# One transformer layer with 16 experts: weight splits of the expert loop taken from a table that a scan fills, and ScalarE's copy of results put behind the rounding of the turned product

**Profiler page.** How to read it: one execution, slowest core, us unless ns; L and a number is a source line. 1 busy time by engine, 2 the same in 40 slices (tenths; PEclk the granted TensorE clock), 3 DMA queues, 4 the chain that set the end, 5 groups by cost and what they waited for, 6 DMA issues and landing times.

```text
span 693.1 us, 12581 instructions
## 1 busy us (share of the span) xinstructions
PE 552.3 (80%) x2965; PEld 394.9 (57%) x2966; DVE 400.4 (58%) x829; ACT 272.6 (39%) x501; POOL 229.6 (33%) x335
## 2 busy tenths in 40 slices
PE   4688989888967886988777796279999899899930
PEld 3454556555433564666555475157777667677720
DVE  5547666666532478687668867744535455623225
ACT  3225343434322245344244323044545545633313
POOL 0102332333121023332125555414444344544322
PEclk9658999999777579697999898689999999999975
DMA  7022465235537396904201134757867677755666
GB/s 251 5 66 90 138 226 203 92 126 211 210 122 281 122 324 238 364 17 166 92 1 64 66 143 176 250 203 186 196 117 186 180 190 192 190 107 99 120 160 234
DMA packets 50518, 110.99 MB, mean 160 GB/s; under 512 B 7474, under 2 KB 9140, under 8 KB 48820
## 3 DMA queue, kind: packets, MB, share of 16 engines
q1 hardware_dynamic: 40724, 72.83, 30.3%
q0 software_dynamic: 9760, 37.75, 21.7%
HBM read 44.22 MB, written 66.08 MB: 159 GB/s over the span
## 4 chain that ended last, share of the span: by engine, by line
PE 56%; DVE 11%; issue 9%; DMA 9%; ACT 6%; POOL 6%; SPq 1%; ACTq 1%; DVEq 1%; POOLq 0%
PE pair L467 9%; PE pair L469 7%; PE pair L468 7%; POOL dispatched L1822 3%; PE qkv_ps L467 3%; DMA w_raw<-in_experts 2%; PE pair L698 2%; PE qkv_ps L469 2%; PE qkv_ps L468 2%; PE pair L878 2%; DVE neg_max L984 2%; PE out_a L467 2%; DMA qT<-maxT 2%; PE pair L545 2%; PE pair L519 2%
## 5 line engine op out<-in xcount | busy, mean ns | idle before, releaser
L1871 POOL DMA_INDIRECT sums<-y_sb,slot_rows x38 | 62.6, 1646 | 61.9 <-ACT y_sb L1713 48.0
L467 PE MATMUL pair<-w_lo,xsT_hi 128*128 (+1 forms) x160 | 67.5, 422 | 5.1 <-DVE xsT_lo L1411 4.6
L1761 POOL TENSOR_SCALAR_AFFINE_SELECT probs<-probs 128x1024 f32<-128x1024 f32 x32 | 35.0, 1092 | 104.2 <-ACT probs L1510 104.2
L469 PE MATMUL pair<-w_hi,xsT_hi 128*128 (+1 forms) x160 | 63.5, 397 | 0.0
L468 PE MATMUL pair<-w_hi,xsT_lo 128*128 (+1 forms) x160 | 63.0, 394 | 0.0
L1787 POOL TENSOR_TENSOR xprob<-xprob,xrec 128x512 f32<-128x512 f32 x32 | 33.4, 1047 | 85.0 <-DVE xrec L1128 84.9
L984 DVE TENSOR_REDUCE neg_max<-pair 128x8 f32<-128x1024 f32 x32 | 39.1, 1222 | 35.9 <-PE pair L523 35.9
L1346 DVE TENSOR_TENSOR w_lo<-w_raw,w_hi (+1 forms) x72 | 45.1, 684 | 11.4 <-ACT w_hi L1644 11.2
L1424 DVE TENSOR_TENSOR zT_lo<-pair,zT_hi 128x256 fp32r<-128x256 f32 x39 | 16.6, 424 | 55.8 <-ACT zT_hi L1706 55.8
L1510 ACT ACTIVATE probs<-pair 128x1024 f32<-128x1024 f32 x32 | 32.9, 1030 | 33.8 <-PE pair L545 33.6
L1418 DVE TENSOR_TENSOR z<-silu_g,pair 128x256 f32<-128x256 f32 x39 | 16.3, 419 | 45.9 <-ACT silu_g L1700 45.9
(11 more groups left out here) (330 smaller groups left out, 1419.6 us busy)
## 6 DMA issues: line engine op xcount, KB each, us to landing
dispatched<-blank SPq DMA_DIRECT2D x145, 272.0 KB, 3.5
w_raw<-in_experts POOLq DMA_DIRECT2D x11, 1536.0 KB, 8.1
xs_in<-dispatched SPq DMA_DIRECT2D x41, 272.0 KB, 3.6
x<-sums SPq DMA_DIRECT2D x16, 256.0 KB, 5.7
sums<-blank SPq DMA_DIRECT2D x10, 256.0 KB
xT<-in_xT SPq DMA_DIRECT2D x8, 256.0 KB, 3.7
x_in<-in_x SPq DMA_DIRECT2D x8, 256.0 KB, 3.0
ctxT<-in_ctxT SPq DMA_DIRECT2D x8, 256.0 KB, 2.9
```

What stands on the lines that cost most here:

```text
L467: pe.matmul(out, stat_hi, mov_lo, start=start, stop=False)
L469: return pe.matmul(out, stat_hi, mov_hi, start=False, stop=stop)
L1761: pool.affine_select(out=pr, in_=pr, pattern=[[0, 2 * REP], [1, 128]], compare_op=ALU.is_ge, fill=0.0, base=0, channel_multiplier=-1).then ...
L1871: pool.indirect_dma_start(acc_dram[q], bass.IndirectOffsetOnAxis(ap=slot_rows[q][:, 0:1], axis=0), y_sb[q][:], None, compute_op=ALU.add).t ...
```

**Old kernel.**

| what | value |
|---|---|
| device time, median of 3 runs | 689.23 us (686.1 to 691.01) |
| the profiled execution, its own time | 695.11 us |
| its span in the trace | 693.1 us, mean granted clock 0.871 |
| TensorE busy over the span | 552.3 us (80%) |
| VectorE, ScalarE, GpSimd busy | 400.4, 272.6, 229.6 us |
| first and last product of the expert loop | 453.9 and 663.8 us |
| VectorE's last write of the tables before the loop | starts at 439.54 us, takes 0.74 |
| one of the small operations of the tables (128x1) | 0.15 to 0.17 us, the next starts 0.19 to 0.20 us later |
| the last scatter of rows to DRAM lands | 444.14 us |
| first xs_in of the loop lands | 450.95 us |
| the last result copy, ScalarE | starts at 661.09 us |

**Computes.**

```python
scores = jax.nn.sigmoid(x @ gate_w.T) + bias
topk_w, topk_idx = jax.lax.top_k(scores, TOPK)          # TOPK = 4 of 16
topk_w = topk_w / (jnp.sum(topk_w, axis=-1, keepdims=True) + 1e-20)
cw = jnp.sum(jax.nn.one_hot(topk_idx, E, dtype=x.dtype) * topk_w[..., None], axis=1)
g = jnp.einsum('th,eih->eti', x, Wg)
u = jnp.einsum('th,eih->eti', x, Wu)
z = jax.nn.silu(g) * u
zw = z * cw.T[:, :, None]
out = jnp.einsum('eti,ehi->th', zw, Wd)
out = out + jax.nn.silu(x @ Sg.T) * (x @ Su.T) @ Sd.T
```

**Modification.** The tables get other contents for the splits, and one more row. Two new columns bound, for each slot, how many half experts (parts of three chunks) should have been split: at most those of experts whose slots came two steps ago plus three, at least those of the expert of the slot two steps on. A scan over the 64 slots, with minimum and maximum, turns them into a running count that grows by one part in a step where the bounds let it. The words of the table give the number of the part, and ScalarE and VectorE do that part, and the next as well if the count grew by two, with chunk and buffer worked out in registers. Besides, ScalarE's copy of slot t-1's results, which stood ahead of its rounding of the turned z of slot t, stands behind it.

```diff
@@ slot_tables
-                link(dve.tensor_scalar(work[:, 0:1], work[:, 1:2], 1.0, None, ALU.is_equal))
                 link(dve.tensor_scalar(work[:, 1:2], work[:, 1:2], 0.0, None, ALU.is_equal))
-                link(dve.tensor_scalar(passed[:], slots_to[:], slot_no[:, 0:1], 1.0, ALU.subtract, ALU.is_equal))
-                link(dve.tensor_tensor(passed[:], passed[:], in_use[:], ALU.mult))
-                link(dve.tensor_reduce(work[:, 2:3], passed[:], AX.X, ALU.add))
-                link(dve.scalar_tensor_tensor(out=work[:, 0:1], in0=work[:, 1:2], scalar=work[:, 2:3], in1=work[:, 0:1], op0=ALU.mult, op1=ALU.add))
-                link(dve.scalar_tensor_tensor(out=work[:, 2:3], in0=column(0), scalar=1.0, in1=last_used[:], op0=ALU.add, op1=ALU.is_lt))
                 link(dve.tensor_copy(work[:, 4:5], work[:, 1:2]))
-                link(dve.tensor_tensor(col[:, 9:10], work[:, 0:1], work[:, 2:3], ALU.mult))
-                link(dve.tensor_tensor(work[:, 1:2], work[:, 1:2], work[:, 2:3], ALU.mult))
+                for i, shift, most in ((3, -2.0, SETS - 1.0), (9, 2.0, 0.0)):
+                    link(dve.tensor_scalar(work[:, 2:3], slot_no[:], shift, None, ALU.add))
+                    link(dve.tensor_scalar(passed[:], slots_to[:], work[:, 2:3], None, ALU.is_le))
+                    total(work[:, 2:3], in_use)
+                    link(dve.scalar_tensor_tensor(out=work[:, 2:3], in0=work[:, 2:3], scalar=most, in1=last_used[:], op0=ALU.add, op1=ALU.min))
+                    link(dve.tensor_scalar(work[:, 2:3], work[:, 2:3], 2.0, 2.0, ALU.mult, ALU.add))
+                    link(dve.tensor_tensor(column(i), work[:, 2:3], slot_no[:], ALU.subtract))
+                link(dve.tensor_copy(column(10), slot_no[:]))
...
-                link(dve.tensor_scalar(work[:, 3:4], column(1), float(SETS - 2), -float(SETS), ALU.is_ge, ALU.mult))
-                link(dve.scalar_tensor_tensor(out=work[:, 2:3], in0=column(1), scalar=2.0, in1=work[:, 3:4], op0=ALU.add, op1=ALU.add))
-
-                link(dve.scalar_tensor_tensor(out=work[:, 3:4], in0=column(0), scalar=4.0, in1=work[:, 2:3], op0=ALU.mult, op1=ALU.add))
-                link(dve.scalar_tensor_tensor(out=column(9), in0=work[:, 3:4], scalar=4.0, in1=column(9), op0=ALU.add, op1=ALU.mult))
-                link(dve.scalar_tensor_tensor(out=column(3), in0=work[:, 3:4], scalar=4.0, in1=work[:, 1:2], op0=ALU.add, op1=ALU.mult))
...
+                link(dve.memset(paced[:], 2.0 * 2 + 1))
+                link(dve.tensor_copy(ahead_by[:], row(9)))
+                link(dve.tensor_tensor_scan(paced[:, 1:], row(3), ahead_by[:], 2.0 * 2 + 1, ALU.min, ALU.max))
+                link(dve.tensor_tensor(ahead_by[:], paced[:, 1:], paced[:, 0:NT], ALU.subtract))
+                link(dve.scalar_tensor_tensor(out=part_no[:], in0=paced[:, 0:NT], scalar=-1.0, in1=row(10), op0=ALU.add, op1=ALU.add))
+                for i in (0, 1):
+                    link(dve.scalar_tensor_tensor(out=words[:, i], in0=ahead_by[:], scalar=float(i), in1=part_no[:], op0=ALU.is_ge, op1=ALU.mult))
...
-                dve.tensor_copy(tab[:, 1:], qkv_ps[0:1, NT:COLS * NT].rearrange("o (i t) -> o i t", t=NT)).then_inc(tables_ready, 1)
+                link(dve.tensor_copy(tab[:, 1:], qkv_ps[0:1, NT:COLS * NT].rearrange("o (i t) -> o i t", t=NT)))
+                dve.tensor_copy(tab[:, 3], words[:, 0])
+                dve.tensor_copy(tab[:, 9], words[:, 1]).then_inc(tables_ready, 1)
@@ ScalarE (VectorE's next_part_low is alike, with a wait for each rounded chunk and the subtraction)
-            def next_expert_high(t, word, chunks):
+            def next_part_high(word, more):
 
                 with act.If(word > 0):
-                    k, buf = (word >> 2) - 1, (word % 4).with_bounds(min_val=0, max_val=SETS - 1)
-                    act.wait_ge(w_in, k * 16 + 64)
-                    split_high(buf, w_hi_ready, chunks)
+                    part = word + more
+                    buf = ((part >> 1) % 4).with_bounds(min_val=0, max_val=SETS - 1)
+                    act.wait_ge(w_in, (part >> 1) * 16 + 32)
+                    for i in range(PART):
+                        c = ((part % 2) * PART + i).with_bounds(min_val=0, max_val=WCH - 1)
+                        hi, raw = (w[:, bass.ds(buf, 1), bass.ds(c, 1)].rearrange("k o c n -> k (o c n)") for w in (w_hi, w_raw))
+                        act.copy(hi, raw).then_inc(w_hi_ready, 1)
...
-                early = act.value_load(tab[0:1, 3, bass.ds(t, 1)], min_val=0, max_val=4 * NE)
-                late = act.value_load(tab[0:1, 9, bass.ds(t, 1)], min_val=0, max_val=4 * NE)
+                one = act.value_load(tab[0:1, 3, bass.ds(t, 1)], min_val=0, max_val=2 * NE)
+                two = act.value_load(tab[0:1, 9, bass.ds(t, 1)], min_val=0, max_val=2 * NE)
+                slot_z_high(t)
                 if not isinstance(t, int) or t > 0:
                     y_copy(t - 1, 1 - q)
-                slot_z_high(t)
-                next_expert_high(t, early, EARLY)
-                next_expert_high(t, late, LATE)
+                next_part_high(one, 0)
+                next_part_high(two, 1)
```

More of the change, by code:

```diff
@@ L59 @@
 SETS = 4
-COLS = 10
+COLS = 11
 HB = B // 2
 WCH = KC + FC
-EARLY, LATE = range(WCH // 2), range(WCH // 2, WCH)
+PART = WCH // 2
 EPS = 1e-5
@@ L204, in program @@
         work = sb("work", [128, 8]); col = sb("col", [128, COLS])
-        tab_f = sb("tab_f", [1, NT + 1]); tab = sb("tab", [1, COLS, NT], I32);
+        tab_f = sb("tab_f", [1, NT + 1]); paced = sb("paced", [1, NT + 1]); ahead_by = sb("ahead_by", [1, NT]); part_no = sb("part_no", [1, NT]); words = sb("words", [1, 2, NT]); tab = sb("tab", [1, COLS, NT], I32);
         stored_f = sb("stored_f", [1, 2]); stored = sb("stored", [1, 2], I32)
@@ L1332, in slot_tables, with row @@
                 dve.tensor_copy(stored[:], stored_f[:])
+                def row(i):
+                    return qkv_ps[0:1, NT * i:NT * (i + 1)]
+                link(dve.memset(paced[:], 2.0 * 2 + 1))
[5 more added lines that the diff above has]
+                    link(dve.scalar_tensor_tensor(out=words[:, i], in0=ahead_by[:], scalar=float(i), in1=part_no[:], op0=ALU.is_ge, op1=ALU.mult))
                 link(dve.memset(tab_f[:], 0.0))
@@ L1425, in slot_z_low, with next_part_low @@
                                   ALU.subtract).then_inc(zT_lo_ready, 1)
-            def next_expert_low(t, word, chunks):
+            def next_part_low(word, more):
                 with dve.If(word > 0):
-                    k, buf = (word >> 2) - 1, (word % 4).with_bounds(min_val=0, max_val=SETS - 1)
-                    split_low(buf, w_hi_ready, w_lo_ready, (k + 2) * WCH, chunks)
+                    part = word + more
+                    buf = ((part >> 1) % 4).with_bounds(min_val=0, max_val=SETS - 1)
+                    for i in range(PART):
+                        c = ((part % 2) * PART + i).with_bounds(min_val=0, max_val=WCH - 1)
+                        dve.wait_ge(w_hi_ready, part * PART + i + 1)
+                        dve.sem_inc(held)
+                        hi, lo, raw = (w[:, bass.ds(buf, 1), bass.ds(c, 1)].rearrange("k o c n -> k (o c n)") for w in (w_hi, w_lo, w_raw))
+                        dve.tensor_tensor(lo, raw, hi.bitcast(F32), ALU.subtract).then_inc(w_lo_ready, 1)
             split_low(1, w_hi_ready, w_lo_ready, WCH)
@@ L1438, in step @@
                 slot_x_low(t + 1, 1 - q)
-                early = dve.value_load(tab[0:1, 3, bass.ds(t, 1)], min_val=0, max_val=4 * NE)
-                late = dve.value_load(tab[0:1, 9, bass.ds(t, 1)], min_val=0, max_val=4 * NE)
+                one = dve.value_load(tab[0:1, 3, bass.ds(t, 1)], min_val=0, max_val=2 * NE)
+                two = dve.value_load(tab[0:1, 9, bass.ds(t, 1)], min_val=0, max_val=2 * NE)
                 slot_z_low(t)
-                next_expert_low(t, early, EARLY)
-                next_expert_low(t, late, LATE)
+                next_part_low(one, 0)
+                next_part_low(two, 1)
             slot_steps(dve, step, 1)
```

**After the run.** Slower: a run takes 1.3% more time than it did.

The changed kernel took 698.41 us (697.09 to 700.77, 4 runs) against 690.12 us (686.1 to 691.94, 4 runs) before: a ratio of 1.0132, 95% interval 1.0087 to 1.0177. Timed again on another occasion, it was 695.1 us against 691.07 us, ratio 1.0072 (1.0036 to 1.0108). By these ratios it is slower by 5 to 9 us, where 4 us faster was forecast. Both traces that follow are of single executions; that of the kernel before was one of the slower ones (695.11 us), so their spans, 697.9 and 693.1 us, differ by less than the medians.

The account below looks back on a forecast made before the run. TensorE was taken to bound the expert loop. A gain of 5 us less 0.8 us at the end, about 4 us net, gave 685 us from 689.2; forecast 685.5 us, 8 times in 10 between 680.5 and 690.5.

Parts of the forecast that it names:

- TensorE paces the loop: Expert loop: TensorE sets the pace, so the change can win no more than TensorE's idle time.
- a gain of 5 of 8 us of idle time: Expert loop: TensorE's waits, 7.0 us from 470 to 664 us plus about 1 us for first steps; 5 us won.
- the longer tables stay hidden: Table setup ahead of the loop: some eleven more small operations, about 2.3 us, hidden behind the scatter landing 3.9 us later.
- the later load: After the tables: the next load of weights starts 2 us later, the one exception to the hidden table work.
- 0.8 us at the end: Last copy of results: waits for the turn and rounding of an unused slot, 0.8 us, paid in full.
- The named way to be slower: ScalarE's queue: parts up to three experts ahead wait for weights, four new waits of 2.5 us, less the gain: 695 us.

**Why the prediction was wrong.**

**The main cause: ScalarE's copy of results waits for an addition that stands behind a load of weights, and splits now stand behind that copy.** GpSimd's queue carries loads and additions. Near slot 20 an addition was issued 5.8 us after its results were copied, since GpSimd's program has a load of 1.5 MB ahead of it, and it landed 8.3 us after its issue instead of 4.8. ScalarE's copy two slots later, which must not overwrite the buffer before, waited 3.9 us. ScalarE takes its work in order, so splits, the next silu, z and TensorE came late: TensorE idled for 3.1 us and then ran at a granted clock of 0.50 for some 6 us. With the additions taken from a constant tile, so that the copy need not wait (the experts' results are then missing from the sums), the changed kernel took 688.3 us instead of 695.1, 0.9969 (0.9939 to 0.9999) of the kernel before instead of 1.0072 (1.0036 to 1.0108); the kernel before gained nothing from it (0.9986, 0.9956 to 1.0015). The expert loop took 195.4 us without this wait, and 200.2 to 205.7 us in the four traces of kernels that have the scan, the old order on GpSimd and the wait.

**Right: TensorE paces the loop, and spreading the splits is worth about 5 us there.** Forecast was a gain of 5 of 8 us of idle time. With the copy's wait gone on both sides, the loop took 195.4 us with the scan and 200.9 without: 5.5 us, from one trace of each. The steps in which six chunks were split, and those that waited for weights, had been up to 7.2 us long; in the changed kernel's trace ScalarE waits for no weights at all. Of the whole time only 2.2 us were left (688.3 against 690.5), and the intervals overlap; the later start of the loop, by some 3 us, would account for the rest, which was not measured apart.

**Failed: that this gain would reach the end.** Only the waits then seen on TensorE were counted. ScalarE's waits for additions, 7.6 us in four pieces of at most 2.5, were in the kernel before and put at nothing. They cost nothing there, as the kernel before gained nothing when they were taken away: no split stood behind the copy in these four steps, and the next silu still had to wait for TensorE, by 0.5 to 1.7 us. The piece near slot 20, the kernel before:

```profile
562.79 0.69 ACT L1713 ACTIVATE y_sb<-out_a,slot_weight 128x512 f32<-128x512 f32 x1 [1.72 <-DMA sums<-y_sb,slot_rows]
563.38 0.36 ACT L1706 CAST zT_hi<-pair 128x256 fp32r<-128x256 f32 x1
565.07 0.38 ACT L1700 ACTIVATE silu_g<-pair 128x256 f32<-128x256 f32 x1 [1.33 <-PE pair L469]
```

The scan moved splits behind the copies that wait: in the changed kernel three chunks (1.64 us) follow the copy at 566.50, and only then comes the silu. It is so in all eight waits for additions of over 1.2 us in the traces with the scan, and in none of the seven with the old splits. Besides, the faster loop asks sooner. At the second of two loads close together, the kernel before wanted to copy slot 18's results 7.4 us after that load was issued, and the addition of slot 16 had landed after 9.0: a wait of 1.7 us. In the changed kernel it wanted to after 6.2 us, and the addition had landed after 10.0: a wait of 3.9. How much each of the two does was not measured apart. Where TensorE's clock fell, the loss was about twice its wait: after 3.1 us of idle time the two steps took 17.1 us, some 7 more than two others. The steps around slot 20 (three of them) took 22.6 us, the slowest three of the kernel before 19.3. So in the first pair of traces the loop was 1.8 us longer instead of 5 shorter, and began 3.0 us later; together that is their whole difference of 4.8 us.

**Failed: that the longer tables stay hidden.** It was reasoned that the scatter lands 3.9 us after the tables were ready, so 2.3 us more (2.6 were measured) would not show. But the load of the third expert's weights starts when the tables are ready, and in nine of ten traces the first rows of slots landed 7.8 to 9.0 us after that load was issued, whenever they were issued themselves; the exception, 3.1 us, is a second trace of the changed kernel, in which the rows were read within 0.06 us of the load. With nothing but 2.5 us of delay added to the tables, the old kernel took 1.0039 (0.9997 to 1.0081) of its time, 2.7 us; with the table row for that load written first, the changed kernel's rows came 3.7 us sooner after the scatter, and it took 688.1 us, which is more than the rows explain and stays open in part. The prediction named the later load and gave it no price. That this is one of two losses, about 2.5 us of the 5 to 9, rests on the traces, since the interval of the delay alone touches 1.

**Nearly right: the copy's new place costs little.** Forecast were 0.8 us at the end. In the traces the last copy starts 1.9 us after the last silu in the kernel before, and 2.3 in the changed one: 0.4. With the copy moved alone the kernel took 1.0041 (1.0 to 1.0082) of its time, so up to that much may be its share. The place may matter for how a wait reaches TensorE: with the scan and the copy in its old place, one of 4.7 us came to TensorE in pieces of at most 1.0, the clock stayed at 1.00, and two steps took 7.9 and 5.9 us instead of 8.8 and 8.3; one trace each, so it is not shown that the place did it.

**The named way to be slower was another one.** It was that ScalarE would wait in its queue for weights. The place, ScalarE's order, was right; what it waited for was the additions. In kernels with the scan, waits for weights appeared (12.6 us) only when GpSimd issued additions ahead of loads, and that kernel was the slowest, at 704.7 us.

**What to carry to other kernels.**

Before a loop's limiting engine is sped up, list every wait that an in-order helper engine already has for a DMA, even where it costs nothing: a faster loop reaches it sooner. Ask also what the change puts behind each such wait: a wait that was free with nothing behind it cost time here as soon as work for the critical chain stood behind it. Price small transfers behind or beside a large one by when the large one lands; give their buffer more depth, or keep its reuse away from the engine that feeds the critical chain (neither was tried here). Work added to a setup step is hidden only if everything that it releases, loads included, is hidden.

**What the runs showed of the hardware that was not expected.**

- A read of 272 KB (pieces of 2,176 bytes) on SyncE's queue beside a load of 1.5 MB (pieces of 12,288 bytes, as many) on GpSimd's went three ways in ten traces, by when it was issued. About 0.3 us after the load: its first piece started behind 12 to 16 of the load's 128, then both took turns piece by piece, and it took 7.8 to 8.8 us (five traces). About 3 us after the load: its first piece started only behind 124 to 127 of the 128, and it took 4.9 to 5.7 us (four). Issued 0.06 us after it: its pieces started ahead of the load's, and it took 3.0 us (one). Measured from the issue of the load, the first nine are all 7.8 to 9.0 us.
- After a wait of 3.1 us, and after others of 1.9 to 2.2 us, TensorE's granted clock was at 0.50 for a time, and the step took 2.3 to 3.2 us more. Waits of up to 1.7 us in the kernel before had no such sequel.
- An unchanged kernel's time ranged over 682.2 to 701.9 us in 35 runs.
